# A four-layer fused kernel on eight cores: its early weight loads cut into smaller pieces, one key gather merged and moved

## The chip, the cores and the metric

The kernel runs on the eight cores of one Trainium2 chip. Each core works on 4 of the 32 sequences, and no core waits for another. The metric is the time of one execution in microseconds (us) on the device, that of the slowest core; lower is better. The median of three runs before the change is 204.05 us.

## What is computed

All data are 32-bit floats. Each of the 32 sequences has 32 tokens of width 512, and four layers add to the running value `x` in turn:

```
x = x + L0(x)   # low-rank adapter of rank 16, one of 8, chosen by the sequence
x = x + L1(x)   # a 512x512 weight, one of 16 "experts", chosen by the sequence
x = x + L2(x)   # one shared 512x512 weight, and a low-rank term of rank 32
x = x + L3(x)   # attention with a paged key and value cache
```

Layer 3 projects to 32 query heads and 8 key and value heads of width 128, normalises and rotates queries and keys, then attends over 512 cached keys and values of the sequence (16 pages of 32, chosen by a block table) and its 32 new ones, and projects back to 512. Its weights are 20 blocks of 1 MB: 2 for keys, 2 for values, 8 for queries, 8 for the output.

## The kernel before

Every engine has its own instruction list, written out by hand, and semaphores order them. A core's 4 sequences make 128 tokens, so each layer is one tile of 128 rows.

**Loads on SyncE's queue** (L273 to L322; `q1` in the DMA views). First the small inputs (`ids`, `x_t`, `w0b`, `w0a`, `w2b`, `w2a`, `norm_w`). Then SyncE waits at L284 until the first part of the experts' weights has landed, loads `w2` (1 MB, second layer's weight, L285) and then the blocks of layer 3 in order (L295 to L310). Blocks 0 to 3 go to `w_in` at once; blocks 4 to 7 go to `w_more`, which lies where the experts' weights were, once layer 1 is done (L298); block 8 and on go to `w_in` again, each once the block that lay there has been used (L305).

**Gathers on GpSimd's queue** (L325 to L418; `q0` in the DMA views). One gather fetches 128 rows by an index per partition. The experts' weights come in two groups of four gathers, one per sequence (L333): three quarters of the 512 input channels (`l1_w`, rows of 6 KB, 3.1 MB in all), then the last quarter (`l1_w_last`, rows of 2 KB, 1 MB). The cached keys of sequence 0 come in two halves of 1 MB (`k_pairs`, rows of 8 KB; L368 to L372), issued when blocks 4 and 6 have landed. Behind them GpSimd places the new keys of the first two heads (`place_new_keys`, L373 to L375), then does its share of the rotation for queries (`add_halves`) and the other gathers: keys and values of a sequence in one gather each, rows of 16 KB.

**TensorE** (L820 to L1035) runs layer 0, then layer 1 in four steps over the quarters of the input channels (`for kc`, L846): before the first it waits for the first group of gathers, before the last for the second group. Layer 2 follows (L861 to L879), then `project(m)` for the layer-3 blocks 0 to 11, each waiting for its whole block (L883), with the turns of queries and keys (`turn_qk`) between. In front of block 10 stands `turn_k(0)` (L1001), which turns the first cached keys and waits for them at L926. Then `scores`, `turn_p`, `values`, and so on for 32 units (4 sequences by 8 key heads), and at the end the output blocks.

VectorE computes the row indices of the gathers (L587 to L596), the masks, the rotation tables from `norm_w` (L648), and later the largest share of the work beside TensorE.

Of the kernel before, what the change touches and what calls it, by code (L numbers as in the profile page):

```python
# [14 lines left out]
I32 = mybir.dt.int32  # L15
# [4 lines left out]
P = 128  # L20
# [16 lines left out]
BW = KC * 512  # L37
UNITS = B * HK
WRING = 4
SPLIT_FROM = HK * (B - 1)  # L40
AHEAD = 8
R0, N0 = 16, 8
# [35 lines left out]
def build(nc, a, out):  # L78
    with ExitStack() as ctx:
        def sb(name, shape, dt=F32):  # L80
            return ctx.enter_context(nc.sbuf_tensor(name, [P] + shape, dt))
# [8 lines left out]
        ids = sb("ids", [T_N], I32)  # L90
        e_idx = sb("e_idx", [B], I32)
        kv_idx = sb("kv_idx", [B], I32)
        k0_idx = sb("k0_idx", [2], I32)
        len_b = sb("len_b", [B])
        mask0, mask2, mask24 = sb("mask0", [B]), sb("mask2", [B]), sb("mask24", [B])
        pos = sb("pos", [1])
# [20 lines left out]
        def place(name, shape, dt=F32):  # L117
# [13 lines left out]
        attn_end = at[0]  # L131
        at[0] = early
        w0b, w0a = place("w0b", [KC, P]), place("w0a", [DM])
        w2, w2a, w2b = place("w2", [KC, DM]), place("w2a", [KC, N2 * R2]), place("w2b", [DM])
        l1_tok = place("l1_tok", [DM])
        at[0] = max(at[0], attn_end)

# [39 lines left out]

        ids_in, const_in, x_in, norm_in, numbered = (
            sem("ids_in"), sem("const_in"), sem("x_in"), sem("norm_in"), sem("numbered"))
        w0b_in, w0a_in, w2a_in, w2_in, w2b_in = (  # L180
            sem("w0b_in"), sem("w0a_in"), sem("w2a_in"), sem("w2_in"), sem("w2b_in"))
        w2b_copied = sem("w2b_copied")
        exp_in = [sem(f"exp_in{h}") for h in range(2)]
        k_in = [sem(f"k_in{b}") for b in range(B)]
        v_in = [sem(f"v_in{b}") for b in range(B)]
        vn_in = [sem(f"vn_in{b}") for b in range(B)]
        w_ready = [sem(f"w_ready{r}") for r in range(WRING)]
        more_ready = [sem(f"more_ready{r}") for r in range(WRING)]
        out_stored = sem("out_stored")
# [83 lines left out]
        @block.sync  # L273
        def _(sp):
            sp.dma_start(ids[:], a["ids"]).then_inc(ids_in, 16)
            sp.dma_start(x_t[:], a["x_t"]).then_inc(x_in, 16)
            sp.dma_start(w0b[:], a["l0_b"]).then_inc(w0b_in, 16)
            sp.dma_start(w0a[:], a["l0_a"]).then_inc(w0a_in, 16)

            sp.dma_start(w2b[0:R2], a["l2_b"]).then_inc(w2b_in, 16)  # L280
            sp.dma_start(w2a[:], a["l2_a"]).then_inc(w2a_in, 16)
            sp.dma_start(norm_w[:], a["norms"]).then_inc(norm_in, 16)

            sp.wait_ge(exp_in[0], 16 * B)  # L284
            sp.dma_start(w2[:], a["l2_w"]).then_inc(w2_in, 16)  # L285

            def load_new_values(b):
                sp.wait_ge(v_copied, VB)
                sp.wait_ge(v_padded, b % 2 + 1)
                if b >= 2:  # L290

                    sp.wait_ge(pv_done, HK * (b - 1))
                sp.dma_start(v_buf[b % 2][0:S, VCH], v_tok[S * b:S * (b + 1)]).then_inc(vn_in[b], 16)

            for m in range(NPRO + OB):  # L295
                if m == WRING:

                    sp.wait_ge(l1_done, 1)  # L298
                elif NPRO <= m < NPRO + WRING:

                    sp.wait_ge(pv_done, (HK // 2, HK - 1, SPLIT_FROM - 3, SPLIT_FROM - 1)[m - NPRO])
                old = m - (WRING if m >= NPRO else 2 * WRING)
                if 0 <= old < NPRO:

                    sp.wait_ge(proj_done, old + 1)  # L305
                elif old >= NPRO:

                    for c in range(KC * (old - NPRO + 1) - 2, KC * (old - NPRO + 1)):
                        w_low_ready(sp, c)
                sp.dma_start(block_home(m), a["l3_w"][m]).then_inc(block_ready(m)[0], 16)  # L310
                if m == NPRO - 1:
                    load_new_values(0)
                    load_new_values(1)
                if m == NPRO + 1:
                    load_new_values(2)
                    load_new_values(3)

            for h in range(2):
                cols = slice(DM // 2 * h, DM // 2 * (h + 1))
                sp.wait_ge(y_copied, h + 1)  # L320
                sp.dma_start(out[:, cols], out_sb[:, cols]).then_inc(out_stored, 16)
            sp.wait_ge(out_stored, 32)  # L322
# [3 lines left out]
        def _(pool):  # L326
# [3 lines left out]
            nc.gpsimd.iota(positions[:], pattern=[[1, VCH], [VCH, P]], base=0, channel_multiplier=0).then_inc(numbered, 1)  # L330
            pool.wait_ge(idx_ready, 1)

            for h, (kcs, table) in enumerate(((slice(0, KC - 1), "l1_w"), (slice(KC - 1, KC), "l1_w_last"))):  # L333
                for b in range(B):
                    gather(w_exp[:, b, kcs].rearrange("p k n -> p (k n)"), a[table], e_idx[:, b:b + 1], exp_in[h])
            nc.gpsimd.memset(v_buf[0][:, VCH], 0.0).then_inc(v_padded, 1)
# [28 lines left out]
            pool.wait_ge(l1_done, 1)  # L365
            nc.gpsimd.memset(v_buf[1][:, VCH], 0.0).then_inc(v_padded, 1)

            pool.wait_ge(idx_ready, 3)  # L368
            for h, m in enumerate((KB + VB, KB + VB + 2)):

                pool.wait_ge(*block_ready(m))
                gather(k_buf[0][:, 2 * h:2 * h + 2].rearrange("p c n -> p (c n)"), a["k_pairs"], k0_idx[:, h:h + 1], k_in[0])  # L372
            pool.wait_ge(kn_lo_done, KB)  # L373
            place_new_keys(0)
            place_new_keys(1)  # L375
            for n in range(4, KB + QB):
                pool.wait_ge(roped, n + 1)
                add_halves(nc.gpsimd, n)
                if n == 6:
                    gather_values(0)  # L380
                elif n == 7:

                    pool.wait_ge(proj_done, 2 * WRING)
                    gather_keys(1)
                elif n == 8:
                    place_new_keys(2)
                    place_new_keys(3)
# [182 lines left out]
        def _(dve):  # L570
# [11 lines left out]
            def id_col(c, n):  # L582
# [5 lines left out]
                e_idx[:], ids[:, T_EXP:T_EXP + B], float(P), id_col(T_P, B), ALU.mult, ALU.add).then_inc(idx_ready, 1)  # L588
            nc.vector.scalar_tensor_tensor(
                kv_idx[:], ids[:, T_PAGE:T_EXP], float(PSIZE // VCH), id_col(T_M8, B), ALU.mult, ALU.add).then_inc(idx_ready, 1)  # L590
            dve.wait_ge(idx_ready, 2)


            for h in range(2):
                ins = nc.vector.tensor_scalar(k0_idx[:, h:h + 1], kv_idx[:, 0:1], 2.0, float(h), ALU.mult, ALU.add)
            ins.then_inc(idx_ready, 1)  # L596

            dve.wait_ge(const_in, 16)
            lab = ids[:, T_LAB:T_LAB + B]
# [221 lines left out]
        def _(pe):  # L821
# [22 lines left out]

            pe.wait_ge(l0_added, 1)
            for kc in range(KC):  # L846
                if kc == 0:
                    pe.wait_ge(exp_in[0], 16 * B)
                elif kc == KC - 1:
                    pe.wait_ge(exp_in[1], 16 * B)  # L850
                for b in range(B):
                    ins = mm(ps[seq(b), L1_OUT], x_t[:, kc, seq(b)], w_exp[:, b, kc], kc == 0, kc == KC - 1)
            ins.then_inc(l1_done, 1)
# [12 lines left out]
            for kc in range(KC):  # L866
                ins = mm(ps[R2 * kc:R2 * (kc + 1), L2_LOW, T:2 * T], w2a[:, kc, P:N2 * R2], x_t[:, kc], True, True)
            ins.then_inc(l2_low_done, 1)
            pe.wait_ge(w2_in, 16)
            for h in range(2):  # L870
                for n in range(2):
                    for kc in range(KC):

                        mm(ps[:, L2_OUT[h], tile(n)], w2[:, kc, tile(2 * h + n)], x_t[:, kc], n == 0 and kc == 0, False)
                pe.wait_ge(w2b_copied, 1)
                pe.wait_ge(l2_masked, 1)
                for n in range(2):
                    ins = mm(ps[:, L2_OUT[h], tile(n)], w2b[:, tile(2 * h + n)], low[:], False, n == 1)
                ins.then_inc(l2_done, 1)  # L879


            def project(m, amid=None, late=None):
                pe.wait_ge(*block_ready(m))  # L883
                old = max((o for o in range(m) if PROJ[o] == PROJ[m]), default=None)
                if old is not None:

                    if KB <= old < KB + VB:
                        pe.wait_ge(v_copied, old - KB + 1)
                    else:
                        pe.wait_ge(roped, (old if old < KB else old - VB) + 1)  # L890
                for kc in range(KC):
                    if m == 0 and kc % 2 == 0:
                        pe.wait_ge(l2_added, kc // 2 + 1)
                    if kc == 2 and amid:
                        amid()
                    elif kc == 3 and late:
                        late()
                    ins = mm(ps[:, PROJ[m]], x3_t[:, kc], block_home(m)[:, chunk(kc)], kc == 0, kc == KC - 1)
                ins.then_inc(proj_done, 1)
# [22 lines left out]
            def turn_k(s):  # L922

                b, k = s // HK, s % HK
                if k == 0:
                    pe.wait_ge(k_in[b], 16 * (2 if b == 0 else 1))  # L926
                if s == 0:

                    pe.wait_ge(roped, KB + 3)
                elif s < 4:  # L930
                    pe.wait_ge(k_lo_done, s)
                elif s == 4:

                    pe.wait_ge(roped, KB + QB)
                else:
                    pe.wait_ge(k_lo_done, s - 1)
                for c in range(VCH):
                    ins = nc.tensor.transpose(ps[:, KT_BANK[s], tile(c)], k_buf[b][:, c, tile(k)], ident)  # L938
                ins.then_inc(kt_done, 1)
# [162 lines left out]
```

## Time and profile before

| | |
|---|---|
| median of 3 runs | 204.05 us (204.00 to 204.07) |
| the profiled execution's own time | 204.38 us |
| its span on the slowest core, core 7 | 202.6 us |
| spans of the other cores | 199.3 to 201.8 us |
| TensorE busy | 181.7 us, 90% of the span |
| VectorE, ScalarE, GpSimd busy | 62%, 57%, 29% |
| moved by DMA | 45.41 MB, mean 224 GB/s |

The span runs from the first to the last of the program's instructions on one core; some 1.8 us of the execution's time lie around it. In rows of the trace, L12 is line 12 of the kernel, PE is TensorE (PEld its weight loads), DVE VectorE, ACT ScalarE, POOL GpSimd, SP SyncE; `out<-in` names what an instruction writes and reads, and a `q` behind an engine means its queue of issues. Times are in us from the start of the span.

### The profile page before, as it was taken

What the parts mean: (1) busy time and instruction counts of PE and PEld (TensorE: products, weight loads), DVE (VectorE), ACT (ScalarE), POOL (GpSimd) and SP (SyncE); (2) the same over time, 40 slices, a digit from 0 to 9 for tenths busy, and PEclk for the clock granted to TensorE, in tenths of its full rate; (3) what the DMA queues carried; (4) which work ended last, traced back from release to release, by engine and by line L of the source; (5) the groups of instructions that cost most, each with busy time, mean ns of one, the idle gap of its engine ahead of it and who ended that gap; (6) DMA issues with size and microseconds to landing.
All of it is one profiled execution on the core that took longest, in us unless ns stands there. A gap on an engine that the chain in (4) does not pass through costs nothing.

```text
span 202.6 us, 3468 instructions; the slowest of 8 cores (199.3 to 202.6 us)
## 1 busy us (share of the span) xinstructions
PE 181.7 (90%) x1156; PEld 149.9 (74%) x1156; DVE 125.6 (62%) x342; ACT 115.3 (57%) x307; POOL 59.6 (29%) x119
## 2 busy tenths in 40 slices
PE   4430989999997999999999999999999999999993
PEld 3420248444442556699999999999999999999993
DVE  1061024191499689999886787877877786247770
ACT  2006010352456477788876777777778776548761
POOL 4760010001122244470401524440366440002220
PEclk9999999999999999999999999999999999999999
DMA  3999899999999947978698895517324934006501
GB/s 75 298 314 309 255 281 311 335 340 346 303 315 327 349 117 256 265 309 294 218 291 281 264 336 188 236 26 265 152 97 136 353 70 183 3 0 205 209 0 52
DMA packets 6768, 45.41 MB, mean 224 GB/s; under 512 B 960, under 2 KB 1472, under 8 KB 2912
## 3 DMA queue, kind: packets, MB, share of 16 engines
q1 hardware_dynamic: 4416, 24.13, 36.6%
q0 software_dynamic: 2192, 20.97, 30.7%
q8 instruction: 9, 0.15, 0.3%
q10 hardware_dynamic: 144, 0.10, 0.2%
q14 instruction: 7, 0.06, 0.1%
HBM read 44.41 MB, written 0.26 MB: 221 GB/s over the span
## 4 chain that ended last, share of the span: by engine, by line
PE 72%; DMA 21%; issue 2%; POOL 1%; DVE 1%; ACT 1%; ACTq 0%; DVEq 0%
PE ps L823 56%; DMA w_in<-in_l_w 14%; PE ps L966 8%; PE ps L938 7%; DMA w_exp<-in_l_w,e_idx 7%; POOL w_exp L328 1%; PE ps L919 1%; DMA ids<-in_ids 1%; DVE sm L721 1%; ACT pr L495 0%; ACT k_hi L486 0%; PE ps L857 0%; DVE x_t L618 0%; ACT l_tok L439 0%; ACT r_out L567 0%
## 5 line engine op out<-in xcount | busy, mean ns | idle before, releaser
L823 PE MATMUL ps<-pt,v_buf 128*128 128x128 f32 x320 | 41.0, 275 | 0.0
L823 PEld LDWEIGHTS ps<-pt,v_buf 128*128 128x128 f32 x320 | 38.2, 192 | 0.2 <-issue 0.2
L757 DVE TENSOR_TENSOR k_lo<-ps,k_hi 128x512 fp32r<-128x512 f32 x32 | 22.1, 690 | 16.5 <-ACT k_hi L486 16.5
L823 PE MATMUL ps<-w_in,x_t 128*128 128x512 f32 x64 | 29.1, 594 | 1.4 <-DMA w_in<-in_l_w 1.4
L504 ACT COPY pt<-ps 128x640 f32<-128x640 f32 x32 | 22.2, 692 | 9.5 <-PE ps L966 9.5
L263 POOL TENSOR_TENSOR w_lo<-w_in,w_hi 128x512 fp32r<-128x512 f32 x11 | 14.5, 1320 | 38.7 <-ACT w_hi L521 27.8
L495 ACT ACTIVATE pr<-sm,sm_min 128x544 f32<-128x544 f32 x32 | 24.1, 753 | 0.1
L453 ACT ACTIVATE sq_out<-ps 128x128 f32<-128x128 f32 x40 | 11.1, 278 | 22.8 <-PE ps L823 21.8
L721 DVE CUSTOM_DVE_ANT_0 sm<-ps,mask 128x544 f32<-128x544 f32 x32 | 22.9, 716 | 1.0 <-issue 0.5
L966 PE MATMUL ps<-consts_sb,pr 128*128 128x128 f32 x160 | 22.7, 272 | 0.0
L823 PE MATMUL ps<-k_hi,qo_hi 128*128 128x288 f32 x64 | 21.7, 339 | 0.8 <-DVE sm_min L721 0.7
L823 PEld LDWEIGHTS ps<-w_in,x_t 128*128 128x128 f32 x64 | 11.5, 190 | 13.3 <-issue 11.0
L938 PE MATMUL ps<-consts_sb,k_buf 128*128 128x128 f32 x128 | 19.1, 273 | 0.0
L486 ACT CAST k_hi<-ps 128x512 fp32r<-128x512 f32 x32 | 18.4, 574 | 0.9 <-PE ps L938 0.7
L823 PE MATMUL ps<-k_lo,qo_hi 128*128 128x288 f32 x64 | 18.5, 289 | 0.0
L966 PEld LDWEIGHTS ps<-consts_sb,pr 128*128 128x128 f32 x160 | 18.3, 140 | 0.2
L823 PE MATMUL ps<-k_hi,qo_lo 128*128 128x288 f32 x64 | 18.4, 287 | 0.0
L510 ACT CAST qo_hi<-ps 128x128 fp32r<-128x128 f32 x32 | 8.5, 266 | 14.6 <-PE ps L823 14.6
L733 DVE TENSOR_SCALAR pr<-pr,row_inv 128x544 f32<-128x544 f32 x32 | 16.1, 503 | 1.1
L938 PEld LDWEIGHTS ps<-consts_sb,k_buf 128*128 128x128 f32 x128 | 15.0, 141 | 1.2 <-DVE k_lo L757 0.6
L263 DVE TENSOR_TENSOR w_lo<-w_in,w_hi 128x512 fp32r<-128x512 f32 x21 | 13.3, 693 | 3.6 <-ACT w_hi L521 3.6
L521 ACT CAST w_hi<-w_in 128x512 fp32r<-128x512 f32 x24 | 13.1, 618 | 3.8 <-PE ps L823 3.8
(102 smaller groups left out, 319.6 us busy)
## 6 DMA issues: line engine op xcount, KB each, us to landing
w_in<-in_l_w SPq DMA_DIRECT2D x16, 1024.0 KB, 11.3
w_more<-in_l_w SPq DMA_DIRECT2D x4, 1024.0 KB, 22.6
w<-in_l_w SPq DMA_DIRECT2D x1, 1024.0 KB, 8.4
v_buf<-v_tok SPq DMA_DIRECT2D x4, 128.0 KB, 15.3
w2a<-in_l_a SPq DMA_DIRECT2D x1, 320.0 KB, 6.7
x_t<-in_x_t SPq DMA_DIRECT2D x1, 256.0 KB, 2.8
w0b<-in_l_b SPq DMA_DIRECT2D x1, 256.0 KB, 5.4
w0a<-in_l_a SPq DMA_DIRECT2D x1, 256.0 KB, 5.8
```

Source lines behind the costliest of these rows:

```text
L263: ops.tensor_tensor(w_lo[:, q % 2, chunk(part)], w_in[:, (NPRO + q) % WRING, chunk(part)], w_hi[:, q % 2, chunk(part)].bitcast(F32), ALU.s ...
L453: nc.scalar.activation(sq_out[:], ps[:, PROJ[m], tile(h)], ACT.Square, accum_out=stat[:, n % 2, SQ, h:h + 1]).then_inc(sq_done, 1)
L486: nc.scalar.copy(k_hi[:, s % 2, 0:L], ps[:, KT_BANK[s]]).then_inc(k_hi_done, 1)
L495: nc.scalar.activation(pr[:, s % 2, 0:KEYS], sm[:, s % 2], ACT.Exp, bias=sm_min[:, s % 2:s % 2 + 1], scale=-1.0, accum_out=row_sum[:, s % ...
L504: nc.scalar.copy(pt[:, s % 2], ps[:, PT_A:PT_B + 1].rearrange("p b n -> p (b n)")[:, 0:KPAD]).then_inc(pt_copied, 1)
L521: nc.scalar.copy(w_hi[:, q % 2, chunk(part)], w_in[:, m % WRING, chunk(part)]).then_inc(w_hi_done, 1)
L721: nc.vector.tensor_tensor_reduce(out=sm[:, p], in0=ps[:, 0:2].rearrange("p b n -> p (b n)")[:, SC:SC + KEYS], in1=mask[:, b % 2], scale=-S ...
L733: nc.vector.tensor_scalar(pr[:, p, 0:KEYS], pr[:, p, 0:KEYS], row_inv[:, p:p + 1], None, ALU.mult).then_inc(p_normed, 1)
L757: nc.vector.tensor_tensor(k_lo[:, s % 2, 0:L], ps[:, KT_BANK[s]], k_hi[:, s % 2, 0:L].bitcast(F32), ALU.subtract).then_inc(k_lo_done, 1)
L823: return nc.tensor.matmul(o, lhsT, rhs, start=start, stop=stop)
L938: ins = nc.tensor.transpose(ps[:, KT_BANK[s], tile(c)], k_buf[b][:, c, tile(k)], ident)
L966: ins = nc.tensor.transpose(o, pr[:, s % 2, tile(c)], ident)
```

## The change

The experts' weights are gathered in three groups of four, by input channels: quarters 0 and 1 (rows of 4 KB), quarter 2 and quarter 3 (rows of 2 KB), and TensorE waits for each before the step that needs it. SyncE waits for the second group, and loads the second layer's weight in two halves by output columns, each with its semaphore; `norm_w` is loaded behind them. Blocks 0, 1 and 2 of layer 3 come in two halves each, and `project` waits for the second half in front of its third step. The cached keys of sequence 0 come in one gather of 2 MB (rows of 16 KB), which GpSimd issues after placing the first two heads' new keys and once block 8 has landed; the index for the halves (`k0_idx`) is gone.

```diff
-            sp.dma_start(norm_w[:], a["norms"]).then_inc(norm_in, 16)
-            sp.wait_ge(exp_in[0], 16 * B)
-            sp.dma_start(w2[:], a["l2_w"]).then_inc(w2_in, 16)
+            sp.wait_ge(exp_in[1], 16 * B)
+            for h in range(2):
+                sp.dma_start(w2[:, h], a["l2_w"][h]).then_inc(w2_in[h], 16)
+            sp.dma_start(norm_w[:], a["norms"]).then_inc(norm_in, 16)
...
-                sp.dma_start(block_home(m), a["l3_w"][m]).then_inc(block_ready(m)[0], 16)
+                if m < HALVED:
+                    sp.dma_start(w_in[:, m, 0:BW // 2], a["l3_w"][m, :, 0:BW // 2]).then_inc(half_ready[m], 16)
+                    sp.dma_start(w_in[:, m, BW // 2:BW], a["l3_w"][m, :, BW // 2:BW]).then_inc(w_ready[m], 16)
+                else:
+                    sp.dma_start(block_home(m), a["l3_w"][m]).then_inc(block_ready(m)[0], 16)
...
-            for h, (kcs, table) in enumerate(((slice(0, KC - 1), "l1_w"), (slice(KC - 1, KC), "l1_w_last"))):
+            for h, (kcs, table) in enumerate(((slice(0, 2), "l1_w"), (slice(2, 3), "l1_w_third"), (slice(3, 4), "l1_w_last"))):
                 for b in range(B):
                     gather(w_exp[:, b, kcs].rearrange("p k n -> p (k n)"), a[table], e_idx[:, b:b + 1], exp_in[h])
...
-            pool.wait_ge(idx_ready, 3)
-            for h, m in enumerate((KB + VB, KB + VB + 2)):
-                pool.wait_ge(*block_ready(m))
-                gather(k_buf[0][:, 2 * h:2 * h + 2].rearrange("p c n -> p (c n)"), a["k_pairs"], k0_idx[:, h:h + 1], k_in[0])
             pool.wait_ge(kn_lo_done, KB)
             place_new_keys(0)
             place_new_keys(1)
+            pool.wait_ge(*block_ready(2 * WRING))
+            gather_keys(0)
...
-            dve.wait_ge(idx_ready, 2)
-            for h in range(2):
-                ins = nc.vector.tensor_scalar(k0_idx[:, h:h + 1], kv_idx[:, 0:1], 2.0, float(h), ALU.mult, ALU.add)
-            ins.then_inc(idx_ready, 1)
...
-                if kc == 0:
-                    pe.wait_ge(exp_in[0], 16 * B)
-                elif kc == KC - 1:
-                    pe.wait_ge(exp_in[1], 16 * B)
+                if kc != 1:
+                    pe.wait_ge(exp_in[max(kc - 1, 0)], 16 * B)
...
-            pe.wait_ge(w2_in, 16)
             for h in range(2):
+                pe.wait_ge(w2_in[h], 16)
...
             def project(m, amid=None, late=None):
-                pe.wait_ge(*block_ready(m))
+                if m < HALVED:
+                    pe.wait_ge(half_ready[m], 16)
+                else:
+                    pe.wait_ge(*block_ready(m))
...
+                    if kc == 2 and m < HALVED:
+                        pe.wait_ge(*block_ready(m))
...
-                    pe.wait_ge(k_in[b], 16 * (2 if b == 0 else 1))
+                    pe.wait_ge(k_in[b], 16)
```

## Rows read from the trace of the kernel before

**Rows 1.** Chain of waits in order of time, core 7: start, length, what

```profile
6.99 13.48 DMA w_exp<-in_l_w,e_idx
20.60 6.10 PE ps L823 x32
...
28.27 9.60 PE ps L823 x64
37.88 27.86 DMA w_in<-in_l_w
```

**Rows 2.** TensorE in order of time, core 7; in brackets idle time and its end

```profile
7.16 2.04 PE L823 MATMUL ps<-x_t,w0b 128*128 128x128 f32 x8 [2.13 <-DMA w0b<-in_l_b]
...
29.68 2.05 PE L823 MATMUL ps<-x_t,w 128*128 128x128 f32 x16
...
34.25 13.90 PE L823 MATMUL ps<-w_in,x_t 128*128 128x512 f32 x32
...
65.78 1.98 PE L823 MATMUL ps<-w_in,x_t 128*128 128x512 f32 x4 [1.44 <-DMA w_in<-in_l_w]
...
73.63 0.60 PE L938 MATMUL ps<-consts_sb,k_buf 128*128 128x128 f32 x4
```

**Rows 3.** TensorE in order of time, core 0, 62 to 74 us

```profile
72.89 0.60 PE L938 MATMUL ps<-consts_sb,k_buf 128*128 128x128 f32 x4
```

**Rows 4.** TensorE in layer 1: stretch, length, busy (count), granted clock, DMA, GB/s

```profile
20.60:25.50 4.90, 4.90 (x24) 1.00 0.85 250
```

**Rows 5.** GpSimd in order of time, core 7

```profile
11.88 0.95 POOL L328 DMA_INDIRECT w_exp<-in_l_w_last,e_idx  x1 [0.27 <-issue]
...
46.47 0.96 POOL L328 DMA_INDIRECT k_buf<-in_k_pairs,k_idx  x1 [18.70 <-DMA w_more<-in_l_w]
51.77 0.95 POOL L328 DMA_INDIRECT k_buf<-in_k_pairs,k_idx  x1 [4.35 <-DMA w_more<-in_l_w]
59.74 0.40 POOL L361 CAST k_hi<-kn_hi 128x32 fp32r<-128x32 f32 x1 [7.02 <-DVE kn_lo L751]
...
74.56 0.97 POOL L328 DMA_INDIRECT v_buf<-in_v_rows,kv_idx  x1
...
96.98 1.16 POOL L328 DMA_INDIRECT k_buf<-in_k_rows,kv_idx  x1 [4.76 <-DVE r_out L699]
```

**Rows 6.** DMA issues, last number issue to landing: first group; issues at 11.88, 20.48, 96.98

```profile
w_exp<-in_l_w,e_idx POOLq DMA_INDIRECT x4, 11.3
...
w_exp<-in_l_w_last,e_idx POOLq DMA_INDIRECT x1, 11.6
...
w<-in_l_w SPq DMA_DIRECT2D x1, 1024.0 KB, 8.4
...
k_buf<-in_k_rows,kv_idx POOLq DMA_INDIRECT x1, 12.4
```

**Rows 7.** All DMA queues, 35 to 47 us

```profile
DMA packets 559, 4.08 MB, mean 340 GB/s; under 512 B 62, under 2 KB 62, under 8 KB 62
```

**Rows 8.** DMA by queue, 46.5 to 50.8 us: packets, MB, share of 16 engines

```profile
q0 software_dynamic: 1, 0.01, 1.0%
```

**Rows 9.** DMA by queue, 53 to 60 us

```profile
q0 software_dynamic: 149, 1.09, 51.8%
q1 hardware_dynamic: 152, 1.08, 48.6%
```

**Rows 10.** DMA by queue, 104 to 106 us

```profile
q0 software_dynamic: 22, 0.36, 60.0%
q1 hardware_dynamic: 22, 0.18, 26.7%
```

**Rows 11.** All DMA queues, 63.2 to 77 us

```profile
DMA packets 523, 3.22 MB, mean 233 GB/s; under 512 B 99, under 2 KB 99, under 8 KB 163
```

**Rows 12.** DMA by queue, 108 to 110 us

```profile
q0 software_dynamic: 11, 0.02, 2.2%
```

**Rows 13.** DMA by queue, 76.9 to 78 us

```profile
q0 software_dynamic: 15, 0.25, 77.2%
```

More of the change, by code:

```diff
@@ L39 @@
 WRING = 4
+HALVED = 3
 SPLIT_FROM = HK * (B - 1)
@@ L92, in build @@
         kv_idx = sb("kv_idx", [B], I32)
-        k0_idx = sb("k0_idx", [2], I32)
         len_b = sb("len_b", [B])
@@ L133, in build @@
         w0b, w0a = place("w0b", [KC, P]), place("w0a", [DM])
-        w2, w2a, w2b = place("w2", [KC, DM]), place("w2a", [KC, N2 * R2]), place("w2b", [DM])
+        w2, w2a, w2b = place("w2", [2, KC, DM // 2]), place("w2a", [KC, N2 * R2]), place("w2b", [DM])
         l1_tok = place("l1_tok", [DM])
@@ L179, in build @@
             sem("ids_in"), sem("const_in"), sem("x_in"), sem("norm_in"), sem("numbered"))
-        w0b_in, w0a_in, w2a_in, w2_in, w2b_in = (
-            sem("w0b_in"), sem("w0a_in"), sem("w2a_in"), sem("w2_in"), sem("w2b_in"))
+        w0b_in, w0a_in, w2a_in, w2b_in = sem("w0b_in"), sem("w0a_in"), sem("w2a_in"), sem("w2b_in")
+        w2_in = [sem(f"w2_in{h}") for h in range(2)]
         w2b_copied = sem("w2b_copied")
-        exp_in = [sem(f"exp_in{h}") for h in range(2)]
+        exp_in = [sem(f"exp_in{h}") for h in range(3)]
         k_in = [sem(f"k_in{b}") for b in range(B)]
@@ L186, in build @@
         vn_in = [sem(f"vn_in{b}") for b in range(B)]
+        half_ready = [sem(f"half_ready{m}") for m in range(HALVED)]
         w_ready = [sem(f"w_ready{r}") for r in range(WRING)]
@@ L868, in _ @@
             ins.then_inc(l2_low_done, 1)
-            pe.wait_ge(w2_in, 16)
             for h in range(2):
+                pe.wait_ge(w2_in[h], 16)
                 for n in range(2):
                     for kc in range(KC):
-                        mm(ps[:, L2_OUT[h], tile(n)], w2[:, kc, tile(2 * h + n)], x_t[:, kc], n == 0 and kc == 0, False)
+                        mm(ps[:, L2_OUT[h], tile(n)], w2[:, h, kc, tile(n)], x_t[:, kc], n == 0 and kc == 0, False)
                 pe.wait_ge(w2b_copied, 1)
@@ L1068 @@
         "l0_a": np.asarray(L0_cond_A).transpose(0, 2, 1).reshape(N0 * R0, DM),
-        "l1_w": l1_w[:, :, :KC - 1].reshape(-1, (KC - 1) * DM), "l1_w_last": l1_w[:, :, KC - 1].reshape(-1, DM),
-        "l2_w": fold(L2_cond_W),
+        "l1_w": l1_w[:, :, :2].reshape(-1, 2 * DM), "l1_w_third": l1_w[:, :, 2].reshape(-1, DM), "l1_w_last": l1_w[:, :, KC - 1].reshape(-1, DM),
+        "l2_w": fold(L2_cond_W).reshape(P, KC, 2, DM // 2).transpose(2, 0, 1, 3),
         "l2_a": fold(lora_a.transpose(0, 2, 1).reshape(N2 * R2, DM)),
@@ L1092 @@
         per_core.append({"x_t": np.ascontiguousarray(fold(xs[own].reshape(T, DM))), "ids": ids})
-    shared["k_pairs"] = shared["k_rows"].reshape(PAGES * PSIZE // 2, 2 * HK * HD)
     nc = bacc.Bacc("TRN2", target_bir_lowering=False, num_devices=1)
```

## The prediction

> **What bounds the kernel now.** I read the chain of waits first. It has two stretches of DMA: the experts' weights, until TensorE starts layer 1 at 20.60, and block 8 of layer 3, issued at 37.88 and landed at 65.7 [rows 1]. Between and behind them TensorE is the chain. So in TensorE's own order of time I looked for the idle time that this costs: 1.44 us ahead of block 8, and none ahead of the first key turn, `turn_k(0)`, at 73.63 [rows 2]. On core 0 that turn starts at 72.89 [rows 3]. So the end is set by when TensorE gets to `turn_k(0)`, plus 129 us of dense work (202.6 - 73.6).
>
> The DMA views by queue come last, for they tell whether a transfer can come earlier at all. The engines are full from the start of layer 1 to the first keys: 340 GB/s from 35 to 47 us [rows 7]. There, bringing one transfer forward pushes another back.
>
> **The change, part by part** (core 7).
>
> *Experts in three groups.* 3.15 MB had landed at 6.99 + 13.48 = 20.5 [rows 1]. The new first group is two thirds of that; by bytes from the queue's start it lands between 16.0 (13.48 taken by two thirds) and 18.3 (the median gather's 11.3 behind the issue at 6.99 [rows 6]). I take 17.0. At the early step, 24 instructions in 4.90, 0.204 each [rows 4], the 16 of quarters 0 and 1 end at 20.3. Quarter 2 needs the same 3.15 MB as before, 20.5, and ends at 22.1. The last group lands at 11.88 + 11.6 = 23.5 [rows 5, 6], its 8 instructions take 1.2 to 1.6, and layer 1 ends at 24.9 against 20.60 + 6.10 = 26.7 [rows 1]: **1.8 earlier** (0 if the smaller rows land later, 2.2 at best). The four extra gathers cost GpSimd 4 x (0.95 + 0.27 [rows 5]) = 4.9; it is free at 17.7 and next has work after layer 1, so they cost nothing. The last is issued near 16.8 instead of 11.88, still ahead of its bytes' turn in the queue; without that cover the group lands later and the 1.8 goes.
>
> *Second layer's weight in halves, `norm_w` behind.* The whole landed at 20.48 + 8.4 = 28.9 [rows 6]; its first half, 0.52 MB at 340 GB/s sooner, at 27.3. TensorE comes at 29.68 - 1.8 = 27.9 [rows 2]: no wait. `norm_w` lands some 0.4 behind the second half; VectorE's tables wait for it under the second half's matmuls (2.05 [rows 2]). Without that cover it costs a few tenths.
>
> *Blocks 0 to 2 in halves.* These let TensorE start 1.8 earlier on weights that land when they did. Block 4 had landed by 46.47 [rows 5], TensorE came to it behind block 3 at 34.25 + 13.90 = 48.2 [rows 2], 46.4 now: just in time. Four more issues on SyncE (and `norm_w`'s behind the wait) are free, since blocks land over 10 us behind their issue. The missing index instructions on VectorE lie beside DMA waits: nothing.
>
> *Keys of sequence 0.* Block 6 had landed by 51.77 [rows 5], when the first half gather had hardly flowed. With no gather beside them blocks 7 and 8 follow at 1.05 MB / 340 GB/s = 3.1 each [rows 7], so block 8 lands near 57.9 instead of 65.7. TensorE comes to it at 65.78 - 1.44 - 1.8 = 62.5: **the 1.44 wait goes**. TensorE alone would be at `turn_k(0)` at 73.63 - 1.44 - 1.8 = 70.4.
>
> But the keys are now behind. GpSimd first waits for `kn_lo` (59.74 - 1.8 = 57.9), places keys for some 1.0, then waits for block 8, which is there; the gather goes out at 59.0. Behind it on GpSimd stands `add_halves`, whose input comes later: no cost. The first half gather was issued at 46.47, and up to 50.8 only one packet of its queue had moved [rows 5, 8]: 4.3 us under a full SyncE queue. So the keys start flowing at 63.3. From 63.2 on 3.22 MB were left to move in the kernel before [rows 11]; the bytes up to there are the same, so 3.22 are left now too, but 2.10 of them are keys.
>
> How the queues share is in two stretches: 149 packets against 152 at 8 KB each [rows 9], and 22 against 22 where a key gather's are 16 KB and a block's 8 KB [rows 10]. So the keys' 2.10 MB take 1.05 MB of blocks along: 3.15 MB at 340 GB/s = 9.3, until 72.6. A later key gather had moved all but 0.02 MB by 108 and landed at 96.98 + 12.4 = 109.4 [rows 5, 6, 12]; that lag of 1.4 makes 74.0. **`turn_k(0)` waits 3.6 us and starts at 74.0 instead of 73.63: +0.4.** Blocks 10 and 11 stand behind it on TensorE and wait with it.
>
> The other cores came to `turn_k(0)` earlier (72.89 on core 0) but have the same bytes to move, so they come up to core 7, and the slowest of eight like ones is a little later than one: I add 0.3. Sum: 204.38 + 0.7 = 205.1 for the profiled execution, which is 0.33 above the median; on the median's scale **204.7**. If layer 1 gains nothing, the gather goes out at 60.8, and the same bytes end within a few tenths of the same time: the sum hardly hangs on the 1.8.
>
> Bounds of the keys' unknown landing: below, no wait at all, -3.2 (200.8); above, landing with the last byte of the backlog at 77.0, +3.4 (207.4). I take the value nearest to the sharing that rows 9 and 10 show.
>
> **The rivals.**
>
> *Keys flow sooner (faster).* A value gather issued at 74.56, with the other queue nearly empty, flowed from 76.9 [rows 5, 13]: 2.3 us. If the keys start so, they are 2.0 earlier: -1.3, 202.7; a gather released at block 8's landing with no wait for `kn_lo` gains up to 1.1 more, 201.7. I take 202.3. It decides from 0.7 us earlier than my sum on. For it: 4.3 is the start of a smaller gather. Against: SyncE's queue is as full at 59 as at 46. The Trainium skill, DMA: Bandwidth & Descriptors, section Specifications, puts the first byte of a GpSimd-issued DMA at about 1 us; with that the estimate of the turn's start would be 3.3 us sooner, 70.7, and the time 201.4. The 4.3 in this trace is against that figure.
>
> *TensorE stays at its lower level (slower).* In layer 1 an instruction takes 0.204 for the first 24 and less after; layer 0's 8 take 2.04 where layer 2's 16 take 2.05 [rows 2, 4]. The granted clock reads 1.00 in layer 1 as well, so only the steps show the two levels, 1.2 and 2.4 GHz. TensorE rose after 5 us of unbroken work; now layer 1 has two gaps. The Trainium skill, TensorE: Matmul & The Clock Gate, Part 1, says that the throttled state is the default and activity lifts it; it speaks for this rival, and the trace shows the rise. If layer 2 runs low throughout, its 6.0 us (28.27 to 34.25 [rows 1, 2]) become 12.0, and `turn_k(0)` starts at 70.4 + 6.0 = 76.4: +2.8, 206.8. It decides from two thirds of that on, for 3.6 us are hidden under the keys.
>
> *Both cancel.* The groups and the keys' delay meet: 204.05. It needs the keys 0.7 earlier than summed, or the load order to do nothing because landings are spread over the engines.
>
> **How the numbers follow.** Keys late, as summed: 0.55, own range 203.9 to 206.0. Keys sooner: 0.27. Lower level: 0.12. Cancelled: 0.06. A measurement here can tell about 0.2% (0.4 us) from no change. Within it lie 0.19 of the first, 0.03 of the second, 0.01 of the third and the fourth: 0.29. Faster: 0.24 of the second and 0.02 of the first, 0.26. Slower: 0.34 of the first and 0.11 of the third, 0.45. The range goes from 202.2, which leaves out a third of the second case, to 206.4, which leaves out half of the third.
>
> **What the changed profile would show.** Right: layer 1's first matmul near 17 and its last near 25; block 8 landed near 58 and no wait there; key packets from about 63; TensorE idle for 2 to 4 us ahead of `turn_k(0)`, ended by the key gather, at 74. Wrong: `turn_k(0)` with no wait (the rival above), layer 2 longer than 6.5 us (the lower level), or a wait ahead of blocks 0 to 4, where the whole shift would go before the keys matter.

## The result, and the profile after

The changed kernel takes **209.24 us** (median) against 204.03 us for the kernel before, a ratio of **1.0271 (1.0229 to 1.0313)**: slower by 2.7%, above the upper end of the range, 206.4. The ratio leaves out two of the changed kernel's four executions (207.70 and 226.15 us), in which one die was slower than the other; the quotient of the medians is 1.0255. The profiled execution took 209.62 us; its slowest core is now core 4. The first view gives span and mean granted clock of each core (in the kernel before, every core read 1.000):

```profile
core 0: 205.3 us, clock 0.992
core 1: 200.1 us, clock 1.000
core 2: 204.1 us, clock 0.981
core 3: 206.1 us, clock 0.992
core 4: 207.8 us, clock 0.989
core 5: 202.9 us, clock 0.975
core 6: 201.5 us, clock 0.992
core 7: 203.4 us, clock 0.998
```

Spans that lay within 3.3 us of each other now spread over 7.7, and seven cores lost some clock (core 7 only in its last microsecond). The chain of waits of core 4 (start, length, what) is the counterpart of [rows 1]:

```profile
12.57 7.84 DMA w_exp<-in_l_w_third,e_idx
...
21.75 11.45 DMA w_in<-in_l_w
33.24 3.71 PE ps L820 x8
36.98 24.76 DMA w_in<-in_l_w
62.00 15.18 DMA k_buf<-in_k_rows,kv_idx
77.22 1.12 PE ps L938 x4
```

TensorE of core 4 in order of time, idle time and its end in brackets, is the counterpart of [rows 2]:

```profile
17.22 5.35 PE L820 MATMUL ps<-w_exp,x_t 128*32 128x512 f32 x24 [4.92 <-DMA w_exp<-in_l_w,e_idx]
22.96 1.06 PE L820 MATMUL ps<-w_exp,x_t 128*32 128x512 f32 x8 [0.39 <-DMA w_exp<-in_l_w_last,e_idx]
...
33.24 3.27 PE L820 MATMUL ps<-w_in,x_t 128*128 128x512 f32 x7 [1.47 <-DMA w_in<-in_l_w]
...
64.58 1.88 PE L820 MATMUL ps<-w_in,x_t 128*128 128x512 f32 x4
...
77.22 1.12 PE L938 MATMUL ps<-consts_sb,k_buf 128*128 128x128 f32 x4 [4.25 <-DMA k_buf<-in_k_rows,kv_idx]
```

Layer 1 starts at 17.22 and ends at 24.02. Then come waits that the kernel before did not have: 1.47 us ahead of block 0, 0.99 ahead of block 3 (at 44.80), and 4.25 ahead of `turn_k(0)`. No wait is left ahead of block 8 (64.58). GpSimd of core 4 shows when the keys went out ([rows 5]):

```profile
60.13 0.40 POOL L366 CAST k_hi<-kn_hi 128x32 fp32r<-128x32 f32 x1 [35.00 <-DVE kn_lo L748]
...
62.00 1.17 POOL L333 DMA_INDIRECT k_buf<-in_k_rows,kv_idx  x1 [0.82 <-DMA w_in<-in_l_w]
```

The last view is the granted clock by stretch (stretch, length, busy of PE, PEld, DVE, ACT and POOL with counts, clock, DMA share, GB/s); first core 4 behind the key wait, then core 5 from the last quarter of layer 1 on:

```profile
77.20:80.40 3.20, 3.18 (x7) 1.92 (x8) 0.69 (x1) 0.59 (x1) 1.22 (x2) 0.50 1.04 440
80.40:84.00 3.60, 3.60 (x17) 2.16 (x16) 1.56 (x5) 1.17 (x5) 0.00 (x0) 0.99 1.07 323
```

```profile
23.00:33.20 10.20, 9.36 (x45) 6.64 (x46) 2.64 (x13) 0.65 (x2) 0.95 (x1) 0.50 0.95 280
33.30:36.00 2.70, 2.70 (x25) 2.70 (x25) 0.42 (x1) 0.00 (x0) 0.00 (x0) 1.00 1.05 417
```

On these two cores a wait was paid twice: once as idle time, once as a stretch at 0.50 (1.2 GHz) behind it. The Trainium skill, TensorE: Matmul & The Clock Gate, Part 1, has the throttled state as the default, which activity lifts; the two 0.50 rows, each right behind a wait, agree. Not every wait was paid twice: core 7 waited 3.01 us for the keys and kept its clock.

**The account.** In the kernel before, span less start of `turn_k(0)` is 128.9 to 129.1 on all eight cores. After, it is so on six, and 130.6 and 130.8 on cores 4 and 3, which waited 4.25 and 3.96 for the keys. The start itself was 70.4 to 73.6, mean 72.2; it is now 71.2 to 77.2, mean 74.5. So the slowest span grew by 5.2 us, in these parts: the mean start came 2.3 later, the slowest core's distance from that mean was 2.7 instead of 1.5 (1.3 more), and the clock behind the wait took 1.66.

### The profile page after: what moved, and what is told of

Read it like the earlier page. It is cut to its first block, busy times and chain, and to the rows that moved or that the text cites. A ratio compares the mean times of both kernels' runs of the same rounds, so it can differ in the third digit from the quotient of the medians.

```text
span 207.8 us, 3473 instructions; the slowest of 8 cores (200.1 to 207.8 us)
## 1 busy us (share of the span) xinstructions
PE 184.4 (89%) x1156; PEld 150.4 (72%) x1156; DVE 125.2 (60%) x340; ACT 115.5 (56%) x307; POOL 62.9 (30%) x122
## 4 chain that ended last, share of the span: by engine, by line
PE 61%; DMA 30%; POOL 3%; issue 2%; DVE 1%; ACT 1%; SPq 1%; ACTq 0%; DVEq 0%
PE ps L820 46%; DMA w_in<-in_l_w 17%; PE ps L966 8%; DMA k_buf<-in_k_rows,kv_idx 7%; PE ps L938 7%; DMA w_exp<-in_l_w_third,e_idx 4%; POOL w_exp L333 3%; DMA ids<-in_ids 1%; PE ps L919 1%; DVE sm L718 1%; SPq L285 0%; ACT pr L498 0%; ACT k_hi L489 0%; SPq L286 0%; ACT r_out L570 0%
## 5 line engine op out<-in xcount | busy, mean ns | idle before, releaser
L820 PEld LDWEIGHTS ps<-pt,v_buf 128*128 128x128 f32 x320 | 38.2, 192 | 0.2 <-issue 0.2
L820 PE MATMUL ps<-w_in,x_t 128*128 128x512 f32 x64 | 30.5, 615 | 2.5 <-DMA w_in<-in_l_w 2.5
L456 ACT ACTIVATE sq_out<-ps 128x128 f32<-128x128 f32 x40 | 11.1, 278 | 24.5 <-PE ps L820 23.6
L718 DVE CUSTOM_DVE_ANT_0 sm<-ps,mask 128x544 f32<-128x544 f32 x32 | 22.9, 717 | 1.2 <-PE ps L820 0.6
L938 PE MATMUL ps<-consts_sb,k_buf 128*128 128x128 f32 x128 | 19.6, 278 | 4.3 <-DMA k_buf<-in_k_rows,kv_idx 4.3
L366 POOL CAST k_hi<-kn_hi 128x32 fp32r<-128x32 f32 x32 | 7.2, 225 | 52.6 <-DVE kn_lo L748 35.0
L820 PEld LDWEIGHTS ps<-w_in,x_t 128*128 128x128 f32 x64 | 12.0, 199 | 15.0 <-issue 11.3
L966 PE MATMUL ps<-consts_sb,pr 128*128 128x128 f32 x160 | 22.7, 272 | 0.0
## 6 DMA issues: line engine op xcount, KB each, us to landing
w_more<-in_l_w SPq DMA_DIRECT2D x4, 1024.0 KB, 23.5
```

The costliest lines, as they stand in the source:

```text
L456: nc.scalar.activation(sq_out[:], ps[:, PROJ[m], tile(h)], ACT.Square, accum_out=stat[:, n % 2, SQ, h:h + 1]).then_inc(sq_done, 1)
L718: nc.vector.tensor_tensor_reduce(out=sm[:, p], in0=ps[:, 0:2].rearrange("p b n -> p (b n)")[:, SC:SC + KEYS], in1=mask[:, b % 2], scale=-S ...
L820: return nc.tensor.matmul(o, lhsT, rhs, start=start, stop=stop)
L966: ins = nc.tensor.transpose(o, pr[:, s % 2, tile(c)], ident)
```

## Experiments

Each starts from the kernel before ("before +") or from the changed one ("after +"). Ratios are to the kernel before on the same chip (202.8 to 203.1 us there), with 95% intervals; start means `turn_k(0)`'s.

**Keys back** (after +): the two half gathers behind blocks 4 and 6 again, groups and halves kept.

```diff
+            for h, m in enumerate((KB + VB, KB + VB + 2)):
+                pool.wait_ge(*block_ready(m))
+                gather(k_buf[0][:, 2 * h:2 * h + 2].rearrange("p c n -> p (c n)"), a["k_pairs"], k0_idx[:, h:h + 1], k_in[0])
...
-            pool.wait_ge(*block_ready(2 * WRING))
-            gather_keys(0)
...
```

> The changed kernel, but the keys of sequence 0 again in two half gathers behind blocks 4 and 6, as before. Theory (the late key gather and what its wait does to TensorE make the loss): no wait of over 0.5 us at turn_k(0), no drop of the clock there, 202.5 to 204.5 us. Rival (the smaller pieces slow the early weights, and that is the loss): waits ahead of blocks 0 to 3 stay, 206.5 us or more.

Measured 1.0111 (1.0076 to 1.0146), between theory and rival. About half of the loss goes, yet over 1% stays, without a key wait. On core 3 TensorE waited 5.08 us ahead of the last quarter of layer 1 and ran at half clock from 22.9 to 33.1:

```profile
16.52 4.21 PE L829 MATMUL ps<-w_exp,x_t 128*32 128x512 f32 x24 [4.71 <-issue]
25.82 1.94 PE L829 MATMUL ps<-w_exp,x_t 128*32 128x512 f32 x8 [5.08 <-DMA w_exp<-in_l_w_last,e_idx]
```

What it waited for was little: from 21.6 to 25.6 us the gathers' queue of this core moved its last 13 packets, 0.04 MB, and the last ended at 25.4.

**Keys only** (before +): the single gather behind block 8, nothing else.

```diff
-            for h, m in enumerate((KB + VB, KB + VB + 2)):
...
+            pool.wait_ge(*block_ready(2 * WRING))
+            gather_keys(0)
...
```

> The kernel before, with the change of the key gather alone: one gather of 2 MB behind the new keys of two heads and block 8. Theory: issued near 61, landed near 76, TensorE waits 2 to 4 us at turn_k(0), its clock drops behind that wait on some cores, 206.5 to 208.5 us. Rival (the pieces make the loss): 203.5 to 204.8 us.

Measured 1.0053 (1.0027 to 1.0079), nearer to the rival. Keys landed between 68.7 and 73.0; four cores waited for them, 0.27 to 1.48 us, and no stretch there fell to half clock. The single gather behind block 8 costs something alone, but only a fifth to a quarter of the whole.

**Halves only** (before +): `w2` and blocks 0 to 2 in halves, `norm_w` behind.

```diff
+                if m < HALVED:
+                    sp.dma_start(w_in[:, m, 0:BW // 2], a["l3_w"][m, :, 0:BW // 2]).then_inc(half_ready[m], 16)
+                    sp.dma_start(w_in[:, m, BW // 2:BW], a["l3_w"][m, :, BW // 2:BW]).then_inc(w_ready[m], 16)
...
```

> The kernel before, with the halves alone: the second layer's weight and blocks 0 to 2 in halves, the norm weights behind the former. Theory: TensorE is not earlier, so halves gain nothing, 203.6 to 204.6 us. Rival: pieces with rows of 4 KB move slower, blocks 0 to 3 land 1 us or more later and TensorE waits for them, 205 us or more.

Measured 1.0069 (1.0034 to 1.0104). Four cores (0, 3, 5 and 7) waited 1.2 to 2.0 us ahead of block 8, none ahead of blocks 0 to 3 where the rival had put the waits. Halving is not free: eight of the ten executions took 203.3 to 204.0 us and two, whose slowest cores read a clock of 0.992, 206.0 and 206.2, against 202.83 before.

**Groups only** (before +): the experts in three groups.

```diff
-            for h, (kcs, table) in enumerate(((slice(0, KC - 1), "l1_w"), (slice(KC - 1, KC), "l1_w_last"))):
+            for h, (kcs, table) in enumerate(((slice(0, 2), "l1_w"), (slice(2, 3), "l1_w_third"), (slice(3, 4), "l1_w_last"))):
...
```

> The kernel before, with the experts' weights in three groups alone. Theory: layer 1 ends 1.5 to 2.5 us earlier, TensorE then waits 1 us for the second layer's whole weight, and the early blocks take the rest: 203 to 204.3 us. Rival (the gaps in layer 1 leave TensorE at its lower level in layer 2): layer 2 takes over 7.5 us on two or more cores, 205 us or more.

Measured 1.0037 (0.9999 to 1.0075), so a loss is not clear. Six cores gained (spans 199.0 to 199.8), with starts at 70.0 to 70.9. Cores 6 and 7 did not: 202.7 and 202.4, clock 0.983 each. Core 6:

```profile
15.72 4.23 PE L823 MATMUL ps<-w_exp,x_t 128*32 128x512 f32 x24 [3.72 <-DMA w_exp<-in_l_w,e_idx]
24.52 1.26 PE L823 MATMUL ps<-w_exp,x_t 128*32 128x512 f32 x8 [4.56 <-DMA w_exp<-in_l_w_last,e_idx]
26.25 1.12 PE L855 MATMUL ps<-consts_sb,l_tok 128*128 128x128 f32 x4 [0.47 <-ACT l_tok L439]
27.61 2.63 PE L823 MATMUL ps<-x_t,w2a 128*128 128x128 f32 x16 [0.25 <-DVE x_t L618]
```

Core 6's last group landed at 24.5. In the kernel before it had landed at 22.7 to 23.6 on all eight cores, and TensorE came to that quarter only at 25.5 (20.60 + 4.90 [rows 1, 4], core 7). The late landing is new: in the six kernels here with two groups the last one lands at 21.6 to 23.6 on every core, in the ten with three, issued some 5 us later, at 21.5 to 26.3. With three groups TensorE also arrives near 20, waits, and starts layer 2 at the lower level (16 instructions in 2.63 instead of 1.49 on core 4 of the changed kernel). Those two cores came to `turn_k(0)` 3 us behind the others, and the time is that of the slowest core.

**The changed kernel again**, on the chip of the next three.

> The changed kernel itself, on the chip of the next three. Expected: 207.5 to 209.5 us against 202.8 to 204.1 for the kernel before, with turn_k(0) between 71 and 77 us over the cores, waits of 1 to 4 us for the keys ahead of it, and on two to four cores a stretch of 3 to 10 us at half the granted clock: behind a gap of over 1.3 us inside layer 1, or behind a key wait of about 4 us.

Measured 1.0212 (1.0172 to 1.0252), 207.3 us, just under the expected range. Starts 71.9 to 74.9. Six cores fell to half clock, not two to four, and behind shorter key waits than 4 us. Cores 0, 1, 3, 4 and 5 waited 2.25 to 3.50 for keys, fell to half clock behind it, and their span less start is 130.4 to 130.8; cores 2 and 6 waited 1.76 and 2.64 and kept 129.0 to 129.1. Core 7 waited 3.56 inside layer 1, ran low until 33.5, and came to `turn_k(0)` last of all, at 74.9, with no wait for keys.

**TensorE kept busy in layer 1** (after +): eight matmuls on unused data ahead of the wait for the last group.

```diff
             for kc in range(KC):
+                if kc == KC - 1:
+                    keep_warm(8)
...
```

> The changed kernel with eight matmuls on unused data ahead of the last quarter of layer 1, so that TensorE works through the wait for the last group of experts. Theory (the gap inside layer 1 leaves TensorE at the lower level through layer 2, and that carries the loss): no core runs layer 2 at half clock, kn_lo on the slowest core comes 1 to 3 us earlier, and the time falls to 204.5 to 206. Rival (the loss is that block 8, and the key gather behind it, land late whatever TensorE does): layer 2 at full clock on all cores, but turn_k(0) of the slowest core moves by less than 0.7 us and the time stays within 0.7 of the changed kernel's.

Measured 1.0193 (1.0146 to 1.0240). The time is the rival's, but not its condition: the filling took 2.05 us and ended before the last group landed on cores 0, 1, 2, 3 and 5, which still waited 0.99 to 2.43; three of these fell. The others lost clock behind the key wait (cores 0, 3, 6 and 7). So the falls stayed, and the run tells little between the two.

**TensorE kept busy ahead of the keys** (after +): ten matmuls on unused data ahead of the wait for the keys; the wait for `roped` moves ahead of them.

```diff
+                if s == 0:
+                    pe.wait_ge(roped, KB + 3)
+                    for _ in range(10):
+                        mm(ps[:, KT_BANK[0], 0:P], ident, ident, True, True)
                 if k == 0:
                     pe.wait_ge(k_in[b], 16)
...
```

> The changed kernel with ten matmuls on unused data between roped and the wait for the keys of sequence 0. They take about 1 us on a core that does not wait and fill part of the wait on one that does. Theory (the clock falls behind a key wait of 4 us, and that is 1.66 us of the loss on the slowest core): no core shows half clock behind turn_k(0), span less turn_k(0) is 128.9 on all cores, and the time falls by 1 to 1.7 us against the changed kernel. Rival (the fall of the clock stands on cores that are not the slowest one): the time falls by less than 0.5.

Measured 1.0271 (1.0210 to 1.0331). The clock part of the theory held: span less start is 128.9 to 129.1 on all eight cores, and six cores ended at 202.5 to 203.7. The time did not follow, as the rival had it, for cores 2 and 6 had waited 2.96 and 3.47 inside layer 1 this time, ran layer 2 at half clock, and came to `turn_k(0)` at 76.9 and 78.0, with no wait for keys. The filling itself took 2.2 us (twenty instructions from 71.31 to 73.54 on core 7), not the 1 expected. TensorE, then clock, of core 6:

```profile
16.11 5.35 PE L820 MATMUL ps<-w_exp,x_t 128*32 128x512 f32 x24 [4.42 <-DMA w_exp<-in_l_w,e_idx]
24.93 1.94 PE L820 MATMUL ps<-w_exp,x_t 128*32 128x512 f32 x8 [3.47 <-DMA w_exp<-in_l_w_last,e_idx]
```

```profile
24.80:35.04 10.24, 9.37 (x45) 6.66 (x46) 2.64 (x13) 0.65 (x2) 0.95 (x1) 0.50 0.99 306
73.50:80.00 6.50, 6.50 (x37) 4.68 (x37) 5.73 (x12) 3.85 (x16) 3.34 (x5) 1.00 0.13 30
```

**Both fillings.** The two edits above together.

> Both fillings. Theory (waits cost twice: once as idle time, once as clock): full clock on all cores, and what is left over the kernel before is only the landing of the keys, so the time is the slowest core's key landing plus 128.9 plus 1.5, some 203.5 to 205. Rival (late block 8 and late keys are the whole loss): the time is within 1 us of the changed kernel's.

Measured 1.0175 (1.0131 to 1.0218), 206.9 us: within 1 us of the changed kernel, as the rival had it, and above the 203.5 to 205 of the theory. Behind `turn_k(0)` the clock was full on every core. But cores 0, 3 and 6 waited 2.40, 2.15 and 2.09 behind the filling of layer 1; cores 0 and 6 then ran part of layer 2 low and started at 76.5 and 75.9, core 3 at 75.1, the others at 72.6 to 74.3. Eight matmuls are too few for a late last group, so the theory was not given what it needed.

**After without the groups.** Experts in two groups; halves and the single gather stay.

> The changed kernel with the experts back in two groups; halves and the single key gather stay. Theory (the groups bring TensorE to the last quarter of layer 1 ahead of the latest cores' last gather, and the gap costs the clock in layer 2; the key wait costs it once more): no gap inside layer 1 and layer 2 at full clock on every core, so the part of the loss that remains is a key wait of 1 to 3 us with the clock's fall behind it on some cores; 1.008 to 1.016 times the kernel before. Rival (halves and keys alone make the loss, by late landings): as the changed kernel, 1.02 or over.

Measured 1.0179 (1.0150 to 1.0209): layer 1 has no gap on any core, as the theory said, but the loss is larger than its 1.016, and below the rival's 1.02; the interval reaches both. The gather went out at 59.4 on average, as in "keys only" (59.5), and landed at 73.0 on average instead of 71.2: the halves alone stand between the two. Key waits are 2.40 to 3.76 on five cores; behind 3.14, 3.31 and 3.76 the clock fell, behind 2.40 and 2.53 not. Core 7, TensorE and clock:

```profile
73.83 1.12 PE L940 MATMUL ps<-consts_sb,k_buf 128*128 128x128 f32 x4 [3.76 <-DMA k_buf<-in_k_rows,kv_idx]
74.74 3.62 PE L820 MATMUL ps<-w_in,x_t 128*128 128x512 f32 x4
```

```profile
73.20:79.90 6.70, 6.07 (x14) 3.38 (x15) 0.72 (x2) 1.17 (x2) 2.33 (x3) 0.50 1.00 372
```

What the queues moved in the two kernels from 24 to 36 us, DMA by queue (packets, MB, share of 16 engines), the slowest core of each. First keys only, with whole blocks:

```profile
DMA packets 491, 3.62 MB, mean 302 GB/s; under 512 B 50, under 2 KB 50, under 8 KB 50
q1 hardware_dynamic: 490, 3.60, 101.2%
```

Then this kernel, with halves:

```profile
DMA packets 890, 3.08 MB, mean 257 GB/s; under 512 B 97, under 2 KB 185, under 8 KB 867
q1 hardware_dynamic: 889, 3.06, 96.0%
```

Over the cores, 302 to 336 GB/s there and 257 to 330 here. The busy share is lower and each busy share moves less (3.06/0.960 against 3.60/1.012, some 10%; in "halves only" the slowest core's 3.33/0.956 was 2% less). 0.54 MB less is 1.6 us at 340 GB/s. These rates alone prove little, for the kernel before moved 283 to 322 GB/s in the same window. In "halves only" the four cores that waited for block 8 moved 266 to 279, the other four 320 to 329. The landings are clearer: from the issue of the second layer's weight to the landing of block 4, mean over the cores, it took 23.4 to 24.3 us in the six kernels here with whole blocks and 25.4 to 27.0 in the ten with halves.

**The same, with TensorE kept busy ahead of the keys.** The filling of "TensorE kept busy ahead of the keys".

> The same with ten matmuls on unused data between roped and the key wait. Theory: full clock on every core from layer 1 to the end, and the slowest core's span is its turn_k(0) plus 128.9, near 74.3 + 128.9 = 203.2; 1.003 to 1.009 times the kernel before. Rival (clock plays no part without the groups): within 0.4 us of the kernel with two groups and no filling.

Measured 1.0113 (1.0087 to 1.0139). With full clock from layer 1 to the end on every core (span less start 128.9 to 129.2), the loss drops by 0.7%, or 1.3 us. What is left is a late landing: starts 71.6 to 75.0, part of it the filling's own 2.2 us. A little above the 1.009 expected.

**Groups, filled longer** (before +): three groups and `keep_warm(14)` ahead of the last quarter.

> The kernel before with three expert groups alone, and fourteen matmuls on unused data ahead of the last quarter of layer 1 (3.6 us at the step of the lower level, by the 2.05 that sixteen instructions took), so that TensorE stays busy until near 24.8, when the last gather has landed on all but the latest cores. Theory: layer 2 at full clock on at least seven cores, layer 1 ends at 26 to 26.5 instead of 26.7, and the time is 0.995 to 1.001 times the kernel before: the groups' gain is gone as soon as the latest core's last gather is waited for. Rival (filling takes no time from the groups' gain, 1.8 us): 0.992 or under.

Measured 1.0013 (0.9999 to 1.0028). Layer 2 at full clock on every core, spans 199.5 to 201.6, no loss left, and no gain: the filling ended at 23.7 to 25.8, later than the last group on every core (no wait is left behind it; it had landed at 22.2 to 22.8 on cores 4 to 7), and layer 1 ended at 24.8 to 26.9, against 24.6 to 27.1 in the kernel before. So the filling took the groups' gain.

**Single gather behind block 6** (after +), ahead of the wait for `kn_lo`.

```diff
+            pool.wait_ge(*block_ready(KB + VB + 2))
+            gather_keys(0)
             pool.wait_ge(kn_lo_done, KB)
...
```

> The changed kernel with the single key gather behind block 6, ahead of the wait for kn_lo, instead of behind block 8. Theory (the keys' landing is issue plus 15 us, and bytes brought forward push others back): the gather goes out near 53, keys land at 67 to 70, no wait ahead of turn_k(0), but waits of 2 to 4 us at block 8 or 9 in its place, with the clock's fall behind those of about 4 us; 1.010 to 1.020 times the kernel before. Rival (the single gather's place alone makes the loss): 1.005 or under.

Measured 1.0134 (1.0102 to 1.0167). Keys landed at 67.5 to 68.6, none was waited for, and the waits ahead of the late blocks were at most 1.03, not 2 to 4: the time lies in the theory's range for another reason. Seven cores ended at 199.9 to 201.1; core 6 waited 3.96 inside layer 1, ran low, and ended at 204.0. So with the keys out of the way the groups' clock loss sets the time by itself. This run also shows the two rates that the forecast had assumed. On core 4 the gather was issued at 52.55, under a full SyncE queue:

```profile
52.55 0.96 POOL L333 DMA_INDIRECT k_buf<-in_k_rows,kv_idx  x1 [28.13 <-DMA w_more<-in_l_w]
```

From 52.6 to 56.8 its queue moved nothing, and from 58 to 66 the two shared as 1.79 to 0.87 MB:

```profile
q0 software_dynamic: 112, 1.79, 64.1%
q1 hardware_dynamic: 119, 0.87, 33.6%
```

**Single gather behind block 6 alone** (before +), and the **same with filled groups** (`keep_warm(14)`).

> The kernel before with the two key gathers behind blocks 4 and 6 made one gather behind block 6, and nothing else. Theory: the keys land at 66 to 69, ahead of turn_k(0), block 8 lands earlier since no gather lies beside blocks 5 and 6, and its wait goes: turn_k(0) at 71 to 73, 0.993 to 1.002 times the kernel before. Rival (the wait only moves to block 9 or 10): 1.000 to 1.006.

> The kernel before (whole blocks, whole second layer's weight) with three expert groups, fourteen matmuls on unused data ahead of the last quarter of layer 1, and a single key gather behind block 6. Theory (a part costs by the waits it makes and by the clock behind them; keys that land by 68 make no wait, and the filled gap no fall): turn_k(0) between 70 and 72 on every core, layers 2 and later at full clock, 0.990 to 0.999 times the kernel before. Rival (the halves were what carried the block order, and without them TensorE waits for blocks 8 to 10 instead): waits over 2 us there, 1.003 or over.

Measured 0.9997 (0.9979 to 1.0015) and 1.0012 (0.9994 to 1.0030). In the first no wait of over 0.5 us is left from the first expert to `turn_k(0)` on any core, and starts are 70.0 to 71.8. So a single gather costs nothing by being single; its place behind block 8 did. The gain that the second was to have did not come. No version tried is faster than the kernel before.

## Why the prediction was wrong

The path was right: the keys landed late, and TensorE waited for them. What failed on the slowest core is that the halved weights were to land when they did, that the key gather was to go out at 59.0, and that no term priced the clock behind the wait. A wait ahead of blocks 0 to 4 was among the forecast's own signs of being wrong.

- **Experts in groups, 1.8 us: right on core 4, not on every core.** First matmul at 17.22 (forecast 17.0), end at 24.02 (24.9). But the step had the last gather, issued 5 us later, land where it did before (23.5), "still ahead of its bytes' turn in the queue". In the kernel before 23.5 stood for all cores (22.7 to 23.6); with three groups the landing varies up to 24.9, 25.8 and 26.3 from core to core and run to run. This is where the lower level, priced as a rival at 0.12, came in by its own mechanism: on core 5 the layers ran at 0.50 until 33.2. In the changed kernel's first profile such cores (2, 5 and 6) ended at 201.5 to 204.1, below core 4, and did not set the time; with the key wait's share taken away ("keys back", "gather behind block 6") they did.
- **Halves "free": this step failed.** "Weights that land when they did" is refuted by "after without the groups" against "keys only" (keys 1.8 us later with the same issue) and by block 4, which landed later in every kernel with halves (above). Nor were the engines full "from the start of layer 1": [rows 4] show a share of 0.85 and 250 GB/s. On core 4 block 0 and block 3 are waited for (1.47 and 0.99).
- **Block 8 "near 57.9" and gather "at 59.0": failed by 3 us on the slowest core.** Those two waits put `kn_lo` at 60.13, block 8 landed at 61.7, the gather went out at 62.0. The forecast argued that the sum "hardly hangs on the 1.8", since the same bytes end at the same time. On core 4 it did hang on the issue.
- **Issue to landing, 15.0 (59.0 to 74.0): 15.2 on core 4, but partly by luck.** Over the eight cores it was 10.7 to 15.2, mean 13.5. The terms inside were not all at work: with the gather behind block 6, 4.4 us to the first packet and 2 to 1 by bytes appear (above). In the changed kernel's own profile the first packet came 2.1 to 4.4 us behind the issue, and 0.3 to 1.1 MB of blocks flowed beside the keys. The Trainium skill, DMA: Bandwidth & Descriptors, Specifications, puts the first byte of a GpSimd-issued DMA at about 1 us; none of these rows comes near it.
- **"+0.3 for the slowest of eight": mis-sized.** The mean start is 74.5, near the forecast's 74.0, but only because the issue came 1.8 later than 59.0 on average (60.8) and the landing 1.5 sooner behind it. The slowest start is 2.7 above that mean.
- **The clock behind the key wait: missing.** The forecast saw the idle time of 2 to 4 us ahead of `turn_k(0)` and took what follows for 129 us whatever came ahead of it. Filling that wait gave back 0.7% where the groups were out of the way (1.0179 to 1.0113).

Against the forecast's +0.7 us on the profiled execution, 5.24 came (209.62 against 204.38), 4.54 more; on core 4 these are the issue 3.0, the landing 0.2 and the clock 1.66, less the 0.3 that was allowed for the slowest core: 4.56.

Alone the parts cost 0.5, 0.7 and 0.4% (the last not clear of nothing), together 2.1 to 2.7%. They feed each other: the halves delay what stands last in the queue, the single gather makes that the keys, the wait costs the clock, and the groups draw another core into the lower level.

**What stays open.** Why blocks land later with halves: packet size, the order of `norm_w`, or how landings spread over the 16 engines; only the sum was measured. Why the last packets of the last group trail on one core and not on another, and whether it is the later issue or the smaller rows that allows it. And what wait costs the clock: 2.25 us for the keys did on one core, 2.64 and 3.01 did not on others.

## What to carry to other kernels

Before an engine is brought forward to a transfer's landing, look at how that landing spreads over all cores, and look again in the changed kernel: cutting the transfer changed the spread here, and the earlier wait exposed the latest of eight. Price a new TensorE wait twice: its idle time, and the stretch at half the granted clock that may follow (1.7 us behind one wait here, 2 to 4 us where layer 2 fell). What is issued last in a full queue inherits every delay ahead of it, so a load that TensorE needs soon is better issued earlier: the same single gather cost 0.5% behind block 8 and nothing behind block 6.

## What was not expected of the hardware

- Span less start came in steps: 128.9 to 129.1 with no fall, 130.4 to 130.8 with one at half clock behind the key wait, 132.0 with a longer one (core 7 of the kernel without groups). One core stands between the steps without a fall, at 129.7 (core 1 of the gather behind block 6).
- Where layer 2 fell for 7 us or more, GpSimd began to place the new keys 36.6 to 38.2 us behind the last group's landing, and 34.1 to 35.0 behind it on cores with neither a fall nor a wait of 0.5 us for a block: a cost of some 2 to 4 us.
- With the key wait filled with matmuls on unused data, no stretch at half clock followed `turn_k(0)` on any of the eight cores.
- Three groups of gathers in place of two moved the same bytes, yet the latest of the last landings went from 23.6 to 26.3 us, on single cores; in "keys back" the delay was that of 13 packets.
